# Queries of a max pass held once per head, key-dependent rows reloaded per key third, keys in two buffers

### What does this kernel compute?

```python
attn = jnp.einsum('bqc,bkc->bqk', q * scale, k)
rel_h = jnp.einsum('bhwc,hkc->bhwk', r_q, Rh)
rel_w = jnp.einsum('bhwc,wkc->bhwk', r_q, Rw)
attn = (attn.reshape(B * nh, h, w, h, w) + rel_h[:, :, :, :, None]
        + rel_w[:, :, :, None, :]).reshape(B * nh, S, S)
attn = jax.nn.softmax(attn, axis=-1)
out = (attn @ v)
return out @ proj_w + proj_b
```

### What was edited?

The query block is held once, and the two heads' buffers change with the piece of 9 units; between the key thirds only the 16 rows of the column term are loaded anew. The order of the units goes by half of the queries, key third and head. The keys of the max pass have a buffer for each of two pairs and come in three pieces. GpSimd's list of work is laid out by slots: before each slot's work it waits for the scores of the slot before, and the steps of the sum chain stand at slots 4, 6, 10, 12 and 14 of a chunk.

```diff
-PIECES = 4
-UP = UNITS // PIECES
+GU = 9
+HALF = S // 2
+QA_LOADS = 3
+QA_ROUND = (QA_LOADS + KG - 1) * 16
+KA_PIECES = KG
...
+GROUP_OVER = [[unit_slot(n, g * GU + GU - 1) + 1 for g in range(UNITS // GU)] for n in range(LAST)]
...
+KEY_SLOT = [[18 + 10 * (s * KG + j) for j in range(KG)] for s in range(2)]
+SUM_SLOTS = [(4, 6, 10, 12, 14)] * LAST + [(3, 3, 3, 3, 3)]
...
-INVERT_SLOT = [12] * LAST + [7]
+INVERT_SLOT = [9] * LAST + [7]
...
-            qa = [sb(f"qa{i}", [P, KG, S // 2], F32R) for i in range(2)]
-            ka = sb("ka", [P, 2, S], F32R)
+            qa = [sb(f"qa{i}", [P, HALF], F32R) for i in range(2)]
+            ka = [sb(f"ka{i}", [P, 2, S], F32R) for i in range(2)]
...
-        def load_qa(eng, n, p):
-            s, cols = p % 2, slice(p // 2 * (S // 2), (p // 2 + 1) * (S // 2))
-            d = qa[p % 2].bitcast(F32)
-            for dst, src in ((d[D:D + H], every_group(relH[n, s, 0, :, cols])),
-                             (d[0:D], every_group(qHL[n, s * D:(s + 1) * D, 0, cols])),
-                             (d[D + H:P], relW[n, s, 0].rearrange("(j k) q -> k j q", j=KG)[:, :, cols])):
-                eng.dma_start(dst, src).then_inc(qa_loaded[p % 2], 16)
+        def load_strip(eng, n, s, half, j):
+            eng.dma_start(qa[s].bitcast(F32)[D + H:P], relW[n, s, 0].rearrange("(j k) q -> j k q", j=KG)[
+                j, :, half * HALF:(half + 1) * HALF]).then_inc(qa_loaded[s], 16)
+        def load_qa(eng, n, s, half):
+            cols = slice(half * HALF, (half + 1) * HALF)
+            d = qa[s].bitcast(F32)
+            eng.dma_start(d[D:D + H], relH[n, s, 0, :, cols]).then_inc(qa_loaded[s], 16)
+            eng.dma_start(d[0:D], qHL[n, s * D:(s + 1) * D, 0, cols]).then_inc(qa_loaded[s], 16)
+            load_strip(eng, n, s, half, 0)
+        def load_ka(eng, n, s, j):
+            eng.dma_start(ka[n % 2].bitcast(F32)[0:D, s, j * GK:(j + 1) * GK],
+                          kHL[n, s * D:(s + 1) * D, 0, j * GK:(j + 1) * GK]).then_inc(ka_loaded[s], 16)
...
+                def load_for_units(n, m):
+                    for g in range(UNITS // GU):
+                        if GROUP_OVER[n][g] != m:
+                            continue
+                        half, j, s = g // (2 * KG), g % (2 * KG) // 2, g % 2
+                        pool.wait_ge(unit_done, n * UNITS + (g + 1) * GU)
+                        if j + 1 < KG:
+                            load_strip(pool, n + 1, s, half, j + 1)
+                        elif half == 0:
+                            load_qa(pool, n + 1, s, 1)
+                        elif n + 1 < LAST:
+                            load_qa(pool, n + 2, s, 0)
+                    for s in range(2):
+                        for j in range(KG):
+                            if n + 1 < LAST and KEY_SLOT[s][j] == m:
+                                pool.wait_ge(unit_done, n * UNITS + 2 * GU)
+                                load_ka(pool, n + 2, s, j)
...
+                for n in range(NP):
+                    for m in range(SLOTS):
...
+                        if n < LAST and m:
+                            pool.wait_ge(scores, n * (2 * SLOTS) + 2 * m)
+                            load_for_units(n, m)
...
+                        if t == at[0]:
+                            store_sums(chunk, QN[chunk % QC])
+                        if t == at[1]:
+                            spread_sums(chunk, QN[chunk % QC])
...
-                    p, t, j = u // UP, u % UP // KG, u % KG
-                    s = p % 2
+                    group, t = u // GU, u % GU
+                    half, j, s = group // (2 * KG), group % (2 * KG) // 2, group % 2
+                    if t == 0:
+                        pe.wait_ge(qa_loaded[s], ((n - 1) * 2 + half) * QA_ROUND + (QA_LOADS + j) * 16)
...
-                        mm = nc.tensor.matmul(psG[g][:, i, 0:HN], qa[p % 2][:, j, t * P:(t + 1) * P],
-                                              ka[:, s, j * GK + i * HN:j * GK + (i + 1) * HN], start=True, stop=True)
+                        mm = nc.tensor.matmul(psG[g][:, i, 0:HN], qa[s][:, t * P:(t + 1) * P],
+                                              ka[n % 2][:, s, j * GK + i * HN:j * GK + (i + 1) * HN], start=True, stop=True)
```

More of the change, by code:

```diff
@@ L123, with unit_slot @@
 AT = {g: i for i, g in enumerate(ORDER)}
+def unit_slot(n, u):
+    return next(m for m in range(SLOTS) if ("unit", n + 1, u) in GUESTS[n][m][0] + GUESTS[n][m][1])
+GROUP_OVER = [[unit_slot(n, g * GU + GU - 1) + 1 for g in range(UNITS // GU)] for n in range(LAST)]
+TURN_OVER = [[next(m for m in range(SLOTS) if ("turn", n + 1, half) in GUESTS[n][m][1]) + 1 for half in range(2)]
+             for n in range(LAST)]
+KEY_SLOT = [[18 + 10 * (s * KG + j) for j in range(KG)] for s in range(2)]
+SUM_SLOTS = [(4, 6, 10, 12, 14)] * LAST + [(3, 3, 3, 3, 3)]
 READ = {g: sum(kind in ("unit", "turn") for kind, _, _ in ORDER[:i + 1]) for i, g in enumerate(ORDER)}
@@ L881, in attend @@
         end_stored = [sem(f"end_stored{i}") for i in range(2)]
-        QL, KL, QAL = 12, 7, 3
+        QL, KL = 12, 7
         HN = GK // 2
@@ L953, in load_kv @@
                              ).then_inc(kv_loaded[g], 16)
-        def load_qa(eng, n, p):
-            s, cols = p % 2, slice(p // 2 * (S // 2), (p // 2 + 1) * (S // 2))
-            d = qa[p % 2].bitcast(F32)
-            for dst, src in ((d[D:D + H], every_group(relH[n, s, 0, :, cols])),
-                             (d[0:D], every_group(qHL[n, s * D:(s + 1) * D, 0, cols])),
-                             (d[D + H:P], relW[n, s, 0].rearrange("(j k) q -> k j q", j=KG)[:, :, cols])):
-                eng.dma_start(dst, src).then_inc(qa_loaded[p % 2], 16)
-        def load_ka(eng, n, s):
-            eng.dma_start(ka.bitcast(F32)[0:D, s], kHL[n, s * D:(s + 1) * D, 0]).then_inc(ka_loaded[s], 16)
+        def load_strip(eng, n, s, half, j):
[10 more added lines that the diff above has]
+                          kHL[n, s * D:(s + 1) * D, 0, j * GK:(j + 1) * GK]).then_inc(ka_loaded[s], 16)
         def store_max(eng, n, half):
@@ L1077, in _, with store_sums @@
                 nc.gpsimd.memset(pe_ones[:], 1.0).then_inc(ones_set, 1)
-                for s, slot in enumerate((1, 14)):
+                for s, slot in enumerate((1, 8)):
                     pool.wait_ge(scores, 2 * slot)
[L1081 to L1088, removed]
+                    for j in range(KG):
+                        load_ka(pool, 1, s, j)
+                    load_qa(pool, 1, s, 0)
+                def store_sums(chunk, cols):
                     pool.wait_ge(sum_read, chunk + 1)
@@ L1092, in store_out, with spread_sums, store_inverses @@
                                        inverse[s * D:s * D + 1, 0:cols]).then_inc(sum_moved, 16)
-                    pool.wait_ge(sum_moved, moved + 2 * 16)
+                def spread_sums(chunk, cols):
+                    pool.wait_ge(sum_moved, (chunk * SUM_MOVES + 2) * 16)
                     pool.dma_start(small[:, 0:2 * cols // TT], sumD[0:2 * cols].rearrange("(p f) -> p f", p=TT)
                                    ).then_inc(sum_moved, 16)
+                def store_inverses(chunk, cols):
                     pool.wait_ge(small_set, chunk + 1)
@@ L1099, in store_out, with load_inverses @@
                                    ).then_inc(sum_moved, 16)
-                    pool.wait_ge(sum_moved, moved + 4 * 16)
+                def load_inverses(chunk, cols):
+                    pool.wait_ge(sum_moved, (chunk * SUM_MOVES + 4) * 16)
                     for s in range(2):
@@ L1104, in store_out, with divide_and_store @@
                                        ).then_inc(sum_moved, 16)
-                    pool.wait_ge(sum_moved, moved + SUM_MOVES * 16)
+                def divide_and_store(chunk, cols):
+                    n, c = chunk // QC, chunk % QC
+                    pool.wait_ge(sum_moved, (chunk + 1) * SUM_MOVES * 16)
                     pool.wait_ge(o_copied, chunk + 1)
@@ L1111, in store_out @@
                     pool.dma_start(aD[n][:, Q0[c]:Q0[c] + cols], o[:, chunk % 2, 0:cols]).then_inc(stored[chunk % 2], 16)
[L1113 to L1141, removed]
+                def load_for_units(n, m):
[11 more added lines that the diff above has]
+                    for s in range(2):
+                        for j in range(KG):
+                            if n + 1 < LAST and KEY_SLOT[s][j] == m:
+                                pool.wait_ge(unit_done, n * UNITS + 2 * GU)
+                                load_ka(pool, n + 2, s, j)
+                    for half in range(2):
+                        if TURN_OVER[n][half] == m:
+                            pool.wait_ge(guest_read, READ["turn", n + 1, half])
+                            store_max(pool, n + 1, half)
@@ new lines, in _ @@
+                for n in range(NP):
+                    for m in range(SLOTS):
+                        c, t = m // KT, m % KT
+                        chunk = n * QC + c - 1
```

(39 more changed lines are left out.)

### What does the profiler show before the change?

How to read it: one execution, slowest core, us unless ns; L and a number is a source line. 1 busy time by engine, 2 the same in 40 slices (tenths; PEclk the granted TensorE clock), 3 DMA queues, 4 the chain that set the end, 5 groups by cost and what they waited for, 6 DMA issues and landing times. The chain is left out here.

```text
span 2194.2 us, 29063 instructions; the slowest of 8 cores (2163.4 to 2194.2 us)
## 1 busy us (share of the span) xinstructions
PE 1955.9 (89%) x10734; PEld 1239.9 (57%) x10734; DVE 1490.8 (68%) x1787; ACT 773.3 (35%) x1471; POOL 202.6 (9%) x323
## 2 busy tenths in 40 slices
PE   3999899899469999899989999999899899899978
PEld 2877678899335445444445444444445445455657
DVE  6755465488458777777768776777778777555524
ACT  2454352000024333333334333333334334444431
POOL 0000000000001111011111111111110111101100
PEclk9999999999799999999999999999999999999988
DMA  5455557634676746454573446554572544432123
GB/s 165 145 141 146 161 154 199 167 90 91 126 155 129 141 106 154 105 116 101 111 151 82 104 98 147 120 121 100 106 162 62 113 100 118 125 90 68 44 55 100
DMA packets 194628, 261.63 MB, mean 119 GB/s; under 512 B 27475, under 2 KB 178615, under 8 KB 191623
## 3 DMA queue, kind: packets, MB, share of 16 engines
q1 hardware_dynamic: 161304, 197.33, 37.5%
q0 software_dynamic: 18304, 55.11, 12.4%
q10 hardware_dynamic: 14880, 7.35, 1.3%
HBM read 191.41 MB, written 68.27 MB: 118 GB/s over the span
## 5 line engine op out<-in xcount | busy, mean ns | idle before, releaser
L1365 ACT ACTIVATE attend_prob<-attend_s 128x480 f32<-128x480 f32 (+1 forms) x1080 | 543.8, 553 | 900.1 <-PE attend_s L1282 898.8
L1399 DVE TENSOR_REDUCE attend_part_max<-attend_guest 128x1 f32<-128x768 f32 x540 | 508.5, 953 | 286.7 <-PE attend_guest L1179 285.6
L1431 DVE TENSOR_TENSOR attend_prob_sum<-attend_prob_sum,attend_prob 128x960 f32<-128x960 f32 (+1 forms) x480 | 537.3, 1119 | 51.5 <-ACT attend_prob L1365 48.6
L1281 PE MATMUL attend_s<-attend_q_block,attend_k_block 128*128 128x480 f32 (+1 forms) x1080 | 429.9, 398 | 144.2 <-DMA attend_q_block<-row_logits_scratch 114.3
L1254 PE MATMUL attend_sum<-attend_prob,attend_v 128*64 128x480 f32 (+1 forms) x2160 | 555.0, 594 | 0.0
L1282 PE MATMUL attend_s<-attend_q_block,attend_k_block 113*128 113x480 f32 (+1 forms) x1080 | 413.8, 383 | 0.0
L1179 PEld LDWEIGHTS attend_guest<-attend_ka,attend_qa 128*128 128x128 f32 x1080 | 174.1, 194 | 341.4 <-DVE attend_part_max L1399 204.7
L1281 PEld LDWEIGHTS attend_s<-attend_q_block,attend_k_block 128*128 128x128 f32 x1080 | 210.2, 195 | 249.3 <-DMA attend_q_block<-row_logits_scratch 133.2
L1179 PE MATMUL attend_guest<-attend_ka,attend_qa 128*128 128x384 f32 x1080 | 331.2, 388 | 0.0
L1282 PEld LDWEIGHTS attend_s<-attend_q_block,attend_k_block 113*128 113x128 f32 x1080 | 212.3, 197 | 13.8
L1254 PEld LDWEIGHTS attend_sum<-attend_prob,attend_v 128*64 128x64 f32 x2160 | 111.3, 138 | 169.1 <-issue 125.0
(11 more groups left out here) (149 smaller groups left out, 1247.5 us busy)
## 6 DMA issues: line engine op xcount, KB each, us to landing
attend_q_block<-row_logits_scratch SPq DMA_DIRECT2D x720, 30.0 KB
attend_k_block<-k_split_scratch SPq DMA_DIRECT2D x108, 192.0 KB, 4.4
attend_q_block<-q_split_scratch SPq DMA_DIRECT2D x48, 360.0 KB
attend_qa<-q_split_scratch POOLq DMA_DIRECT2D x20, 864.0 KB, 12.4
attend_qa<-row_logits_scratch POOLq DMA_DIRECT2D x20, 648.0 KB, 8.3
q_split_scratch<-prepare_qk_split SPq DMA_DIRECT2D x24, 480.0 KB, 4.4
k_split_scratch<-prepare_qk_split SPq DMA_DIRECT2D x48, 240.0 KB, 3.8
attend_q_block<-q_split_scratch SPq DMA_DIRECT2D x48, 240.0 KB
```

Of the source, the lines that this page charges most:

```text
L1281: nc.tensor.matmul(out, k0[:, s, keys], q0[:, s, cols], start=True, stop=False)
L1365: nc.scalar.activation(prob[:, (n * SLOTS + m) % NPB, s, 0:QN[c]], psS[(2 * m + s) % NSB][:, 0:QN[c]], ACT.Exp).then_inc(exped, 1)
L1399: nc.vector.tensor_reduce(part_max[:, half, t, j:j + 1], psG[g][:, :, 0:HN], mybir.AxisListType.XY, ALU.max).then_inc(guest_read, 1)
L1431: nc.vector.tensor_tensor(sums, sums, prob[:, buf, :, 0:QN[c]], ALU.add).then_inc(added, 1)
```

### What were the times without the change?

| what | before |
|---|---|
| device time, median of 2 runs | 2221.78 us (2195.24 to 2248.32) |
| profiled execution, its own time | 2196.01 us |
| span of its slowest core | 2194.2 us (others from 2163.4) |
| granted TensorE clock, mean of that core | 0.947 |
| TensorE busy | 1955.9 us, 89% |
| VectorE, ScalarE, GpSimd busy | 1490.8, 773.3, 202.6 us |
| moved by DMA | 261.63 MB, 119 GB/s |
| of it by GpSimd's queue | 55.11 MB |

### What did the forecast say?

TensorE was taken to bound the kernel from 700 to 1740 us, interrupted by refill loads. Eighteen refills at 7 us made 126 us, 112 counted as gained: 2196 us less 112 is 2084 us, range 2052 to 2135.

### Faster or slower?

Faster: a run takes 5.8% less time than it did.

The changed kernel takes 2067.88 us (median of 11 runs, 2062.34 to 2105.26) against 2214.06 us before (10 runs, 2191.18 to 2354.48); the ratio is 0.9417 with a 95% interval of 0.9391 to 0.9442. In some executions the cores of one die, or of both, take longer at a lower granted clock; such executions raise the medians, and the ratios, and the times given for the experiments, leave them out. By the ratio, the 2196 us that the prediction started from become 2068 us: 128 us less.

What follows compares the result with a forecast made beforehand.

Steps and rivals of the forecast that it cites:

- TensorE bounds the stage, and late rows interrupt it: Max pass, 700 to 1740 us: TensorE bounds; refill loads fill the DMA engines and delay exact-pass rows, 101.5 us of waits.
- A burst of a third hides in the lead of the rows: Query refill of 576 KB takes 2.9 us instead of 8.8, mostly hidden as rows are asked for near 6 us ahead.
- The idle time also costs clock: Four 260 us stretches: 84.9 us idle, and a clock shortfall of up to 57 us, partly falling into the idle time.
- the eighteen refills that were counted: Query refills in the steady part of the max pass, priced at 7 us each, 126 us in all.
- The stretch that served as the example: 10 us of the max pass behind a refill: TensorE busy 5.33 us, clock 0.62, 14 matmuls done.
- The strips come in time: Max pass: 40 added strips of 72 KB each have nine units, some 20 us, to arrive.
- The feared outcome: GpSimd issues in order, so 40 strips come 7 us late behind the inverse chain: 280 us less 126, 2350 us.
- The sum: Whole kernel: 112 of 126 us of refill loss gained, 2196 us down to 2084 us.
- the price of a refill: Loss per query refill in the max pass, 5.3 to 8.9 us, taken as 7 us.
- the 14 us held back for rows that would still be late: Part of the 126 us refill loss not counted as gained; 112 us was.
- The keys on their own: Max-pass keys no longer load with the query refill but in separate pieces of 192 KB; no gain priced.

### Why was the prediction right?

**Main cause.** The old kernel loaded every query block of the max pass three times over, 1728 KB in one go, and this burst delayed the small row loads of the exact scores that TensorE needs two to three slots later. Cutting the burst to 576 KB took 91.6 us of TensorE's waits for those rows away (114.3 to 22.7 us from 500 us on) and, as its clock no longer fell behind each wait, 40.9 us of busy time for the same matmuls (1955.9 to 1915.0). That this and not the rest of the change is the cause, two runs show from both sides: with the bytes cut alone, in the old order of work, the kernel took 2068.52 us, in one execution (2067.88 for the whole change, as the median); with the whole change made, but two more copies of the block loaded into a tile that nobody reads (1728 KB a refill again), it took 2200.81 us, 1.0012 of the kernel before.

**TensorE bounds the stage, and late rows interrupt it.** Right. The prediction held that TensorE is busy throughout except where a refill makes the rows late. After the change TensorE is idle for 9.0 of the 1040 us from 700 us on, against 84.9 before. The Trainium skill ("DMA: Bandwidth & Descriptors", Issuing engines are not separate DMA queues) says that loads issued from different engines run on the same 16 DMA engines and interleave. The traces agree: the rows are SyncE's and the refill is GpSimd's, and the rows come late in stretches where the DMA engines are full (share 1.04).

**A burst of a third hides in the lead of the rows.** Right, though its price was too low: the prediction gave 576 KB 2.9 us by bandwidth, and its largest part took 5.1 us from issue to landing (12.4 with three times the bytes). The lead was enough for that as well: in a stretch of the kernel before without a refill, rows issued at 931.0 us are for scores that start at 937.4, 6.4 us later, and in a stretch with a refill at 200 GB/s of the kernel after TensorE was busy all of 10 us.

**The idle time also costs clock.** Right. The prediction priced a refill between 5.3 us, idle time alone, and 8.9, with all of the clock's shortfall, and took 7. From the first matmul of the max pass to the first of the output projection the kernel after takes 130.8 us less (1294.3 to 1163.5). Put down to the eighteen refills that were counted, and with the 11.7 us that TensorE still waits from 640 us on, that is an estimate of near 8 us each. The stretch that served as the example, with TensorE busy 5.33 of 10 us, lies behind one of the refills that bring 576 KB of keys along: in the 24 us behind those, TensorE waits 5.6 us for rows on average (eight of them from 700 us on), behind those without keys 4.4 (ten). The Trainium skill ("TensorE: Matmul & The Clock Gate", Part 1) holds that the array's clock is throttled by default, that activity releases it, and that the two levels are 1.2 and 2.4 GHz. The traces agree as far as they go: the granted clock is 0.62 as the mean of the stretch with TensorE busy 5.33 of 10 us, and 1.00 where it is busy throughout.

**The strips come in time.** Right. The feared outcome, 40 loads of the sixteen changing rows each late behind GpSimd's chain of sums and a time of 2350 us, did not come: TensorE waited for no query load at all from 640 to 1920 us.

**The sum.** 112 us were forecast and 128 came by the ratio; 2084 us stood for 2068, inside the range. The term that was mis-sized is the price of a refill, 7 us where the estimate above gives near 8. Of the 14 us held back for rows that would still be late, 11.7 us of waits did stay. That only eighteen of the twenty refills were priced cost little: from the issue of the first refill to 24 us behind the second, TensorE waits 18.4 us for rows in the kernel before and still 13.7 in the kernel after.

**The keys on their own.** The prediction took them as part of the relief without a price. They hardly count: with the key pieces put back behind the refill the kernel took 2073.8 us, ratio 0.9443 (0.9422 to 0.9465) against 0.9417 (0.9391 to 0.9442) for the whole change. The pacing by slots shows no gain of its own either, as the run with the bytes cut alone had none of it. Whether the pacing is needed for the strips was not tried, and whether a burst delays the rows by its bytes or by its number of packets stays open, as the two went together for the query loads in every run.

### What carries over to other kernels?

Where a tightly timed stream of small loads shares the DMA engines with large refills, look at the size of one refill in one go, not at the mean load: the same 55.11 MB on GpSimd's queue cost 101.5 us of waits in the kernel before, in bursts of 1728 KB, and 27.7 us in the changed kernel with the whole block loaded anew for each third of the keys, in bursts of 576 KB. Compare the time that a burst takes to land (12.4 us before, 5.1 after, for its largest part) with the lead of the small loads (6.4 us here), in the stretches where the DMA share is near 1. An operand that is held several times because a few of its rows change can be held once, with those rows reloaded, if there is work in between to hide the reload.

### What did the runs show of the hardware that was not expected?

The loss is not in proportion to the burst. Take the kernel before, and the same kernel with the query block loaded once, on one core of each, and count how long TensorE waits for the rows in the 24 us behind a refill. Behind ten refills of 576 KB it does not wait at all; behind eight of 576 KB with 576 KB of keys it waits 0.9 us on average, behind ten of 1728 KB 4.4 us, and behind eight of 1728 KB with 576 KB of keys 5.6 us (a second core of each gives 0.0, 0.5, 3.4 and 5.4). A third of the whole gain came through the clock besides (40.9 of 132.3 us).

The rate of the DMA does not tell whether rows come late: at 201 GB/s with the DMA engines full (share 1.04) TensorE was busy 5.33 of 10 us, and at 200 GB/s with a share of 0.75 all of 10 us.

The Trainium skill ("DMA: Bandwidth & Descriptors", Measured) advises transfers of 1 MiB and more for the sake of throughput. These runs show the other side: the changed kernel with the block loaded whole for each third of the keys, in 60 loads of 288 KB for its largest part, took 2077.45 and 2089.57 us, and the kernel before, with 20 loads of 864 KB, 2196.01 us in its profiled execution. What counted was what is issued in one go, not the single load: the changed kernel with 1728 KB a refill in six loads of at most 576 KB took 2200.81 us.
